# Attention: one exponential per score tile, and score banks released one at a time

### What does this kernel compute?

```python
qkv = einsum('oc,bchw->bohw', qkv_w, xn) + qkv_b      # xn: group norm of x, (4, 128, 64, 64)
q, k, v = split(qkv.reshape(B, 3, 4, 32, 4096))
attn = softmax(einsum('bhcd,bhce->bhde', q, k) * 128 ** -0.5, axis=-1)   # 4096 x 4096 per head
out = einsum('bhde,bhce->bhcd', attn, v).reshape(B, C, H, W)
x = einsum('oc,bchw->bohw', proj_w, out) + proj_b + xn
# layers 1 to 3: binary convolution, state-space scan, linear attention
```

### What does the change do?

The exponential of a pair becomes two, one for each tile of 512 columns. Each waits for its own score matmul and frees its own bank; `b_mm` and `exp_done` count tiles in place of pairs. GpSimd and the value matmuls wait for the last tile that they read in place of its pair. The order of the work on every engine stays.

```diff
@@ gpsimd
-            ex, pv, sm = Tally(2), Tally(SLOTS), Tally(ADDS)
+            ex, pv, sm = Tally(4), Tally(SLOTS), Tally(ADDS)
...
-                        if i == 0 or e // 2 != SUMMED[i] // 2:
-                            pool.wait_ge(exp_done, ex.value(e // 2 + 1))
+                        pool.wait_ge(exp_done, ex.value(e + 1))
...
@@ scalar
-                        act.wait_ge(b_mm, bm.next())
-                        nc.scalar.activation(P[:, j % NP, :, :], S[:, 2 * (j % 2):2 * (j % 2) + 2, :], ACT.Exp,
-                                             scale=t.qk_scale[:, 1:2]).then_inc(exp_done, 1)
+                        for k in range(2):
+                            act.wait_ge(b_mm, bm.next())
+                            nc.scalar.activation(P[:, j % NP, k, :], S[:, 2 * (j % 2) + k, :], ACT.Exp,
+                                                 scale=t.qk_scale[:, 1:2]).then_inc(exp_done, 1)
...
@@ tensor
             def pair_scores(h, c, j, i):
-                if i == 0:
-                    pe.wait_ge(exp_done, exf.next())
+                pe.wait_ge(exp_done, exf.next())
                 e = 2 * j + i
                 m = nc.tensor.matmul(S[:, 2 * (j % 2) + i, :], KS[h % 2][0:98, e * 128:(e + 1) * 128], QS[h % 2][0:98, cols(c)], start=True, stop=True)
-                if i == 1:
-                    m.then_inc(b_mm, 1)
+                m.then_inc(b_mm, 1)
...
-                pe.wait_ge(exp_done, ex.value((e + 1 if final else e + 2) // 2 + 1 - ago * PAIRS))
+                pe.wait_ge(exp_done, ex.value((e + 1 if final else e + 2) + 1 - ago * ET))
```

More of the change, by code:

```diff
@@ L293, in chunk @@
                         sm.n += 1
-                    ex.n += PAIRS
+                    ex.n += ET
                     pv.n += SLOTS
-                heads(pool, chunk, lambda h: [(ex, PAIRS), (pv, SLOTS), (sm, ADDS)])
-            batches(pool, batch, [(ex, PAIRS * CHUNKS), (pv, SLOTS * CHUNKS), (sm, ADDS * CHUNKS)])
+                heads(pool, chunk, lambda h: [(ex, ET), (pv, SLOTS), (sm, ADDS)])
+            batches(pool, batch, [(ex, ET * CHUNKS), (pv, SLOTS * CHUNKS), (sm, ADDS * CHUNKS)])
         @block.vector
         def _(dve):
-            for s, k in ((ring_free, 2), (exp_done, 2), (pv_done, 2 * SLOTS), (sum_done, ADDS), (o_copied, 1), (pj_done, 1), (primed, 1)):
+            for s, k in ((ring_free, 2), (exp_done, 4), (pv_done, 2 * SLOTS), (sum_done, ADDS), (o_copied, 1), (pj_done, 1), (primed, 1)):
                 nc.vector.memset(M4[:, 0:1], 0.0).then_inc(s, k)
@@ L433, in chunk @@
                     sm.n += ADDS
-                heads(act, chunk, lambda h: [(bm, PAIRS), (pv, SLOTS), (sm, ADDS), (fin, 1), (lns, 1), (ppm, int(prepped(h, more)))])
+                heads(act, chunk, lambda h: [(bm, ET), (pv, SLOTS), (sm, ADDS), (fin, 1), (lns, 1), (ppm, int(prepped(h, more)))])
                 copy_sums()
@@ L440, in _ @@
                 split_high(0, c)
-            batches(act, batch, [(bm, PAIRS * CHUNKS), (pv, SLOTS * CHUNKS), (sm, ADDS * CHUNKS), (fin, CHUNKS), (lns, CHUNKS), (ppm, CHUNKS)])
+            batches(act, batch, [(bm, ET * CHUNKS), (pv, SLOTS * CHUNKS), (sm, ADDS * CHUNKS), (fin, CHUNKS), (lns, CHUNKS), (ppm, CHUNKS)])
         @block.tensor
@@ L447, in _ @@
             xb, vr, rfr, lod, mc, mrd = Tally(), Tally(), Tally(), Tally(), Tally(), Tally()
-            exf, ex, sm, oc, aod, pjd = Tally(), Tally(2), Tally(ADDS), Tally(1), Tally(), Tally(1)
+            exf, ex, sm, oc, aod, pjd = Tally(), Tally(4), Tally(ADDS), Tally(1), Tally(), Tally(1)
             def entry(what, nh, nc_):
@@ L555, in chunk @@
                         entries(3)
-                    ex.n += PAIRS
+                    ex.n += ET
                     sm.n += ADDS
-                heads(pe, chunk, lambda h: [(rfr, ringed(h, 1, more)), (lod, int(prepped(h, more))), (mc, 1), (mrd, 1), (exf, PAIRS), (ex, PAIRS), (sm, ADDS),
+                heads(pe, chunk, lambda h: [(rfr, ringed(h, 1, more)), (lod, int(prepped(h, more))), (mc, 1), (mrd, 1), (exf, ET), (ex, ET), (sm, ADDS),
                                             (oc, 1), (aod, 1), (pjd, int(h == HEADS - 1))])
@@ L582, in _ @@
             max_rows()
-            batches(pe, batch, [(xb, 1), (vr, 1), (rfr, RING), (lod, CHUNKS), (mc, CHUNKS), (mrd, CHUNKS), (exf, PAIRS * CHUNKS), (ex, PAIRS * CHUNKS),
+            batches(pe, batch, [(xb, 1), (vr, 1), (rfr, RING), (lod, CHUNKS), (mc, CHUNKS), (mrd, CHUNKS), (exf, ET * CHUNKS), (ex, ET * CHUNKS),
                                 (sm, ADDS * CHUNKS), (oc, CHUNKS), (aod, CHUNKS), (pjd, CPB)])
```

### Where does the old version spend its time?

One profiled execution on the slowest core, in us unless ns is written; L12 is line 12 of the kernel. 1 busy time (PEld: TensorE's weight loads), 2 busy tenths in 40 slices (PEclk: granted clock), 3 DMA queues, 4 the chain that ended last, 5 costly groups with the idle time before them and its releaser, 6 DMA issues. The chain is left out here.

```text
span 7017.3 us, 90983 instructions
## 1 busy us (share of the span) xinstructions
PE 5913.1 (84%) x24940; PEld 1852.4 (26%) x24940; DVE 5416.9 (77%) x6674; ACT 4001.8 (57%) x4755; POOL 4799.4 (68%) x3312
## 2 busy tenths in 40 slices
PE   4999988999989899989899999667877878787778
PEld 1222222222222222222222222222323323232335
DVE  5777776777777677777777777479989999998986
ACT  2666655666656566666566666445555555555533
POOL 1888877778877788877788788236656566666651
PEclk7999999999999999999999999878988888898889
DMA  1000000000000000000000000023333333333321
GB/s 52 0 1 0 0 1 1 1 1 0 1 1 0 1 1 0 1 1 0 1 0 0 1 0 0 7 100 126 123 125 121 126 124 124 125 122 126 121 88 48
DMA packets 80618, 293.20 MB, mean 42 GB/s; under 512 B 6741, under 2 KB 8704, under 8 KB 79872
## 3 DMA queue, kind: packets, MB, share of 16 engines
q1 hardware_dynamic: 78988, 289.68, 12.0%
q10 hardware_dynamic: 1396, 0.70, 0.0%
HBM read 279.87 MB, written 10.49 MB: 41 GB/s over the span
## 5 line engine op out<-in xcount | busy, mean ns | idle before, releaser
L292 POOL TENSOR_TENSOR prob_sums<-prob_sums,probs 128x512 f32<-128x512 f32 x2560 | 3255.4, 1272 | 834.0 <-ACT probs L424 670.6
L317 DVE TENSOR_REDUCE block_max<-ring 128x1 f32<-128x512 f32 x4096 | 2621.5, 686 | 799.9 <-PE ring L456 791.6
L424 ACT ACTIVATE probs<-scores,qk_scale 128x1024 f32<-128x1024 f32 x2048 | 2215.5, 1112 | 1571.0 <-PE scores L478 1520.3
L456 PE MATMUL ring<-k_stack,q_stack 96*128 96x512 f16 x4096 | 1603.9, 392 | 348.9 <-DVE block_max L317 214.7
L1096 POOL TENSOR_TENSOR l_state_c<-l_state,l_bc_rows 128x1024 f32<-128x1024 f32 x512 | 1205.9, 2355 | 844.2 <-DVE l_state L1067 843.0
L492 PE MATMUL out_acc<-probs,v_tiles 128*32 128x512 f32 x8192 | 1490.4, 613 | 18.4 <-POOL prob_sums L292 18.1
L478 PE MATMUL scores<-q_stack,k_stack 98*128 (+1 forms) x4096 | 1413.1, 386 | 35.8 <-issue 9.4
L884 PE MATMUL l_y_acc<-l_state_c,l_ident 128*128 128x512 f32 x2048 | 1095.6, 672 | 295.7 <-POOL l_state_c L1096 295.4
L493 PE MATMUL out_acc<-probs,ones_sq 128*1 128x512 f32 x2560 | 1324.3, 599 | 0.0
L1067 DVE TENSOR_TENSOR_SCAN l_state<-l_decay,l_h_in 128x1024 f32<-128x1024 f32 x512 | 1169.4, 2284 | 20.2 <-ACT l_decay L981 7.9
L456 PEld LDWEIGHTS ring<-k_stack,q_stack 96*128 (+1 forms) x4096 | 395.7, 97 | 2122.5 <-DVE block_max L317 1758.6
(11 more groups left out here) (219 smaller groups left out, 3955.6 us busy)
## 6 DMA issues: line engine op xcount, KB each, us to landing
l_bc_rows<-l_bc_dram SPq DMA_DIRECT2D x256, 1024.0 KB, 5.2
x_all<-in_x SPq DMA_DIRECT2D x4, 2048.0 KB, 15.0
out<-out_tile SPq DMA_DIRECT2D x32, 256.0 KB, 2.0
l_bc_dram<-l_bc_rank SPq DMA_DIRECT2D x32, 64.0 KB, 1.6
conv_wt<-in_l_wt SPq DMA_DIRECT2D x1, 576.0 KB, 3.9
conv_wr<-in_l_wr SPq DMA_DIRECT2D x1, 576.0 KB, 4.9
qk_w<-in_qk_w ACTq DMA_DIRECT2D x1, 256.0 KB
l_w_in<-in_l_w_in SPq DMA_DIRECT2D x1, 256.0 KB
```

What stands on the lines that cost most here:

```text
L292: nc.gpsimd.tensor_tensor(PA[:, q, :], src(0) if i == 0 else PA[:, q, :], src(e), ALU.add).then_inc(sum_done, 1)
L317: nc.vector.reduce_max(M8[:, n % DT, n // DT:n // DT + 1], bank, AX.X).then_inc(ring_free, 1)
L424: nc.scalar.activation(P[:, j % NP, :, :], S[:, 2 * (j % 2):2 * (j % 2) + 2, :], ACT.Exp, scale=t.qk_scale[:, 1:2]).then_inc(exp_done, 1)
L456: m = nc.tensor.matmul(bank, QS[nh % 2][0:96, bass.ds(nc_ * CH + (n % DT) * 128, 128)], KS[nh % 2][0:96, (n // DT) * CH:(n // DT + 1) * CH ...
```

### How fast was the old version?

| what | value |
|---|---|
| time, median of 3 runs | 7019.67 us (7015.59 to 7023.86) |
| the profiled execution: its own time | 7019.29 us |
| its span | 7017.3 us |
| stretch 130 to 4440 us (attention): PE, DVE, ACT, POOL busy | 3899.8, 3154.9, 2676.1, 3413.3 us of 4310 |
| granted TensorE clock in that stretch | 0.98 |
| L424 exponentials, 2048 of 128x1024 | 2215.5 us, 1112 ns each |
| L292 sums on GpSimd, 2560 of 128x512 | 3255.4 us, 1272 ns each |
| L317 maxima on VectorE, 4096 of 128x512 | 2621.5 us, 686 ns each |

### What happened to the run time?

New time over old: 0.9943, so faster.

The changed kernel takes 6978.69 us (median of 4 runs, 6976.77 to 6981.58) against 7017.98 us before: a ratio of 0.9943, 95% interval 0.9926 to 0.9960, or 39 us less. The whole of it lies in the attention stage. From the first score matmul of the first chunk to that of the last, the profiled execution before took 4262.9 us and the one after 4223.1 us; what follows took 2612.9 and 2614.8 us.

The account below looks back on a forecast made before the run. No engine was taken as full; TensorE's ordered list sets the pace, idling mostly until VectorE frees ring banks. About 0.35 us in each of 120 chunks, 42 us, was the gain behind the forecast 6978 us, range 6915 to 7025 us.

Parts of the forecast that it names:

- this path: Attention stage, once per chunk: pair 10's exponential delays the high split on ScalarE; VectorE waits 0.79 us each, then TensorE.
- The size per chunk: At the high split behind pair 10's exponential: the split begins 0.27 us earlier by bound, about 0.4 us if passes overlap.
- The bound of 1.18 us for two passes: ScalarE, pair 10's exponential: two passes of 512 columns take at most 2 x 0.588 = 1.18 us.
- 0.35 us in each of the 120 chunks is 42 us: Attention stage: about 0.35 us gained in each of the 120 chunks that prepare a next head, 42 us together.
- Releasing score banks one at a time buys little: TensorE's score banks: it hardly waits for exponentials, so freeing banks singly gains little by itself; no size given.
- ScalarE's added overhead falls into its idle time: ScalarE's exponentials: cutting them adds up to 0.07 us a pair, which falls into ScalarE's idle time.
- The way to the other side: TensorE's list: sixteen added waits cost 0.8 us a chunk, 102 us, giving about 7080 us; chance of slower by over 0.2%: 0.15.

### Why was the prediction right, and where two errors cancelled?

- **The main cause of the outcome.** The changed kernel is 39 us faster (6978.69 against 7017.98 us) because the exponential of pair 10 (the pairs of a chunk count from 0 to 15) starts 0.44 us earlier. Behind it ScalarE does the high split (it writes the high parts of the next head's queries and keys); on that hang VectorE's low split, the row maxima queued behind it, and TensorE, which waits for VectorE to free a bank of the ring that holds the next chunk's scores. With only that one exponential cut, the others whole and the banks freed by pairs, the kernel took 6970.09 us; with only that one left whole and all others cut, 7059.33 us (there it also started 0.06 us later than before, and TensorE ran at half clock in 40 stretches against 24 before). About 22 of the 39 us are the shorter chunks themselves, about 17 us TensorE's clock. The prediction named this path and this exponential, and was right in it.
- **The size per chunk: right.** Forecast were 0.27 to 0.40 us, reckoned with 0.35. The traces show 0.30 us: the exponential starts 0.44 us earlier, but from its start to the split's it now takes 1.16 us in place of 1.01 us. The bound of 1.18 us for two passes came from a pass of 0.588 us of another operation; the exponential of 512 columns takes 0.688 us, and the bound held only because the second pass starts 0.10 us and the split 0.11 us before the one ahead of it ends. The Trainium skill (ScalarE: Activation LUTs, section "What ACT_TABLE_LOAD costs") gives a pass with a one-column operand as about 280 ns plus 0.833 ns for each column, and an overlap of about 93 ns for passes back to back; by that one of 1024 columns is estimated at 1133 ns, one of 512 at 706 ns, two at 1.32 us. The trace agrees within 4%: 1112 ns, 688 ns, 1.27 us.
- **The sum "0.35 us in each of the 120 chunks is 42 us": the step that failed, though the total came out.** It let the gain reach the end unchanged. Chunks at full clock got only 0.19 us shorter, which over the 120 chunks is about 22 us. The missing 0.11 us went into a register step of TensorE's sequencer at each chunk's first score matmul, which runs after the row maxima arrive. With all exponentials cut but the banks waited for by pairs, that step is gone and the next chunk starts 0.11 us earlier.
- **What made up for it: TensorE's clock, which the prediction left out.** TensorE waits behind the splits once a chunk, and behind some of these waits the granted clock fell to 0.50. In the middle chunks of a head the wait went from 1.56 to 1.27 us and the falls from 5 of 90 to none; in the last chunks it went from 2.36 to 2.07 us and the falls from 13 of 15 to 6. The nine chunks at half clock only before (five of the middle, four last ones) are 18.8 us of the difference, the 0.19 us that each gained anyway included. That a longer wait brings more falls is not a rule that these runs show: with pair 10 whole the middle wait was 1.62 us and the clock fell in 23 of 90, but 20 of these in two of the six places, at waits no longer than in the others; what else decides stays open. The Trainium skill (TensorE: Matmul & The Clock Gate, section "A second HAM failure mode: psum-queue depth-cycling") tells of a kernel in which "the PE micro-idles between MM groups frequently enough that HAM oscillates" (PE is TensorE, HAM its clock's control, MM a matmul); this trace agrees in kind, with 24 half-clock stretches before and 12 after. So 6978 us against 6978.69 us measured is partly luck: about 20 us less from one term, about 17 us more from another that was not in the sum.
- **"Releasing score banks one at a time buys little": right.** Banks freed singly earned nothing that shows: with all exponentials cut and the banks freed by pairs, the kernel took 6972.88 us, no slower than with single banks.
- **"ScalarE's added overhead falls into its idle time": right.** Its exponentials take 300 us more in all, 0.15 us a pair and so twice the 0.07 us forecast, and the seven chunks with cut exponentials but no split are still no longer than before (0.2 us shorter together).
- **The way to the other side, sixteen added waits on TensorE per chunk at a supposed 0.05 us each: did not happen** as a sum of sixteen. Up to pair 12 of a chunk the two traces run within 0.01 us, so the waits there cost nothing that shows, and no run shows 0.05 us for each; the one behind the exposed hand-over, the arrival of the row maxima, cost 0.11 us a chunk.

### What carries over to other kernels?

Cutting an operation into smaller ones that start earlier pays only at the place where another engine's chain hangs on its end; find that one (here one exponential of sixteen) and cut it alone, since each further cut can put register or semaphore steps behind an exposed hand-over. When counts of a semaphore are changed, look at the first instruction after each exposed wait: a wait number that was shared with an earlier wait may become one that has to be worked out on the critical path. A recurring wait of TensorE is worth more than its length when the granted clock falls behind it, as it did here behind some waits of 1.56 to 2.42 us, so look at the granted clock behind each such wait before putting a price on it.

### What did the runs show of the hardware that was not expected?

- The granted TensorE clock fell to 0.50 after single waits of 1.56 to 2.42 us in a stage whose mean granted clock is 0.98: in 5 of 90 middle chunks of a head at a mean wait of 1.56 us, in 23 of 90 at 1.62 us, and in none of 90 at 1.27 us in each of three kernels.
- The wait's length doesn't settle it alone. With pair 10 whole, the clock fell in 20 of 30 fifth and sixth chunks of a head and in 3 of 60 other middle chunks with waits as long. In the last chunks of a head the wait was 2.07 us in three kernels, and the clock fell behind it in 6, 11 and 11 of 15; it was 2.36 us before, with 13 of 15, and 2.41 us with pair 10 whole, with 11 of 15.
- At half clock for 3.4 us a middle chunk took about 1.6 us longer (34.17 us for the second chunk of one head before, about 32.6 us for most others in the same place).
- A register step on TensorE's sequencer (0.07 us in the records) behind a wait delayed the next score matmul by 0.11 us; the same steps elsewhere in the chunk, over a thousand more of them, left no trace in its time.
